# Another order of the instructions in the tanh tiles of a fused transformer kernel

### What does this kernel compute?

```python
x = x + tanh(g_xattn[0]) * attention(layernorm(x), ctx)          # 16 heads, 154 keys
x = x + tanh(g_ffn[0]) * ffn(layernorm(x))
...
def ffn(h):                                       # x is 2 x 1024 x 256
    q = h @ W_q.T
    sim = q . keys                                # 4 heads, 2 x 64 keys, top 8 of each
    scores, indices = top 8 of the 64 sums
    de, ue = down_embed[indices], up_embed[indices]
    w = silu((h . de) * softmax(scores))
    return silu(h @ W_up.T) @ W_down.T + w . ue
...
def additive(h, ctx):
    feat = h @ W ; txt = ctx @ Ws
    rho = tanh(txt[:, None, t, :] + feat[:, f, None, :] + b) @ w     # for each f, t
    att = softmax(rho + mask) ; txt_h = att @ ctx
    return tanh(txt_h @ Wcw) * h + tanh(txt_h @ Wcb)
...
x = x + tanh(g_xattn[1]) * additive(layernorm(x), ctx)
x = x + tanh(g_ffn[1]) * top-2 mixture of 8 experts(layernorm(x))
```

### What does the change do?

The instructions stay the same; their order in `front_tanh` changes on three engines. ScalarE does the exponential of the columns (`ffn_exp`) first, the feed-forward tanh (`ffn_up`) behind 16 rows instead of 24, both attention exponentials together behind row 22, and the two large column tanh (`ffn_u`) behind rows 42 and 46 instead of both behind row 50. VectorE begins a tile with the next tile's norm and the first shift of attention scores; the big products over 4096 columns (`ffn_picked`, `ffn_columns`) come later. TensorE does `ffn_up` behind 8 rows instead of 12 and places the rest of the rows otherwise.

```diff
--- before.py
+++ after.py
@@ -676,22 +676,20 @@
             def front_tanh(i, tanh, two):
                 l = i + 2
                 rows = lambda k0, k1: tanh_rows(*tanh, k0, k1)
-                rows(0, 6)
                 ffn_exp(i)
-                rows(6, 24)
+                rows(0, 16)
                 ffn_up(i)
-                rows(24, 30)
+                rows(16, 22)
                 if two:
                     att_exp(l, 0)
-                rows(30, 38)
-                if two:
                     att_exp(l, 1)
+                rows(22, 38)
+                ffn_last(i)
                 rows(38, 42)
-                ffn_last(i)
-                rows(42, 50)
                 ffn_u(i, 0)
+                rows(42, 46)
                 ffn_u(i, 1)
-                rows(50, ROUND)
+                rows(46, ROUND)
 
             for i in range(2):
                 att_exp(i, 0)
@@ -1165,74 +1163,73 @@
 
             def front_tanh(i, u, tanh, one, two, three):
                 j, l, m = i + 1, i + 2, i + 3
-                ffn_picked(i)
-                if two:
-                    att_shift(l, 0)
-                ffn_columns(i)
-                ffn_up(i)
                 if one:
                     ffn_norm(j)
                 if two:
+                    att_shift(l, 0)
+                ffn_picked(i)
+                if one:
+                    ffn_xn(j)
+                ffn_up(i)
+                if two:
                     att_shift(l, 1)
-                ffn_gated(i)
+                ffn_columns(i)
                 if two:
                     att_prob_t(l, 0)
+                    att_prob_t(l, 1)
+                ffn_gated(i)
                 ffn_weigh_last(i)
                 if two:
-                    att_prob_t(l, 1)
-                if one:
-                    ffn_xn(j)
-                ffn_silu(i, 2)
+                    att_prob_t(l, 2)
                 ffn_weigh(i, 0)
                 if two:
-                    att_prob_t(l, 2)
-                ffn_weigh(i, 1)
-                if two:
                     att_prob_t(l, 3)
+                ffn_silu(i, 2)
                 if one:
                     ffn_xn_t(j)
+                ffn_weigh(i, 1)
                 if two:
                     att_prob_t(l, 4)
                 ffn_silu(i, 0)
-                ffn_silu(i, 1)
                 if one:
                     ffn_pq(j)
                 if two:
                     att_o(l)
+                ffn_silu(i, 1)
+                if two:
+                    att_scale(l)
                 ffn_sum(i, 0, False)
                 ffn_sum(i, 1)
                 if two:
-                    att_scale(l)
+                    att_att_t(l)
                 if three:
                     att_norm(m)
-                if two:
-                    att_att_t(l)
                 ffn_w_t(i, 0)
+                if one:
+                    ffn_best(j)
                 if three:
                     att_xn(m)
                 if one:
-                    ffn_best(j)
+                    ffn_grid(j)
+                ffn_w_t(i, 1)
+                if one:
+                    ffn_shift(j)
                 if two:
                     att_add(l)
                 if one:
-                    ffn_grid(j)
-                ffn_w_t(i, 1)
+                    ffn_limits(j)
                 if three:
                     att_xn_t(m)
-                if one:
-                    ffn_shift(j)
-                    ffn_limits(j)
                 ffn_add(i, False)
                 last_norm(i)
                 if one:
                     ffn_row_hits(j)
                 last_xn(i)
+                if three:
+                    att_q(m)
+                last_xn_t(i)
                 if one:
                     ffn_row_limits(j)
-                last_xn_t(i)
-                if three:
-                    att_q(m)
-                if one:
                     ffn_row_least(j)
                 ffn_feat(i, u)
                 rho_round(*tanh)
@@ -1790,59 +1787,57 @@
                 j, l, m = i + 1, i + 2, i + 3
                 one, two, three = not isinstance(i, int) or j < NT, b2 is not None, b3 is not None
                 rows = lambda k0, k1: tanh_rows(*tanh, k0, k1)
-                rows(0, 12)
+                rows(0, 8)
                 ffn_up(i)
-                rows(12, 20)
                 if two:
                     att_scores(l, b2, 1)
-                rows(20, 28)
+                rows(8, 16)
                 ffn_g(i)
-                rows(28, 36)
                 if two:
                     att_prob(l, 0)
                     att_prob(l, 1)
-                ffn_down(i)
+                rows(16, 20)
+                if one:
+                    ffn_turn(j)
+                rows(20, 28)
                 if two:
                     att_prob(l, 2)
-                rows(36, 40)
-                if one:
-                    ffn_turn(j)
-                if two:
                     att_prob(l, 3)
                     att_pv(l, b2, 0)
+                ffn_down(i)
+                rows(28, 40)
+                if two:
                     att_prob(l, 4)
-                rows(40, 44)
-                if two:
                     att_pv(l, b2, 1)
                 if one:
                     ffn_pq(j)
                 if two:
                     att_pv(l, b2, 2)
-                rows(44, 48)
+                    att_pv(l, b2, 3)
+                    att_o(l)
+                rows(40, 48)
                 if two:
-                    att_pv(l, b2, 3)
+                    att_out(l)
                 rows(48, 52)
                 if one:
                     ffn_sims(j)
-                if two:
-                    att_o(l)
-                rows(52, 60)
+                rows(52, 56)
                 ffn_w(i, 0)
                 if two:
-                    att_out(l)
-                rows(60, 64)
-                if two:
                     att_wo(l)
-                rows(64, 68)
                 ffn_w(i, 1)
+                rows(56, 60)
+                ffn_out(i, 0)
+                rows(60, 68)
+                ffn_out(i, 1)
                 if three:
                     att_turn(m)
-                ffn_out(i, 0)
+                rows(68, 72)
                 if three:
                     att_q(m)
-                ffn_out(i, 1)
-                rows(68, ROUND)
+                rows(72, 76)
                 last_turn(i)
+                rows(76, ROUND)
                 ffn_feat(i)
                 if three:
                     att_scores(m, b3, 0)
```

### What did one profiled run look like?

The page is one execution under the profiler, slowest core; times in us unless marked ns, Lnnn a source line. Parts: engine busy times, 40 slices in busy tenths (PEclk is TensorE's granted clock), DMA queues, the critical chain, the costliest instruction groups (busy, mean ns, idle before and its releaser), DMA issues.

```text
span 1532.6 us, 26788 instructions
## 1 busy us (share of the span) xinstructions
PE 1280.5 (84%) x8916; PEld 822.7 (54%) x8917; DVE 1015.6 (66%) x2280; ACT 1049.6 (68%) x1807; POOL 111.7 (7%) x177
## 2 busy tenths in 40 slices
PE   4677777788888888888888887767599999999992
PEld 2456555444544544545435443322266679999991
DVE  3488999889999989999989988656710025121212
ACT  0233343499999799999979999988799973333230
POOL 1000000000000000000000000002220001030004
PEclk9678888699999999999989999866689999999996
DMA  6940000000000000000000000060233344664543
GB/s 217 364 151 0 0 0 0 0 1 3 3 1 3 0 12 3 0 2 2 0 11 2 3 3 3 1 258 30 90 134 125 120 137 164 215 231 173 187 154 116
DMA packets 54266, 111.88 MB, mean 73 GB/s; under 512 B 6952, under 2 KB 42152, under 8 KB 46632
## 3 DMA queue, kind: packets, MB, share of 16 engines
q1 hardware_dynamic: 49528, 101.91, 19.2%
q0 software_dynamic: 3072, 8.39, 1.6%
q10 hardware_dynamic: 1584, 0.53, 0.2%
HBM read 80.04 MB, written 30.67 MB: 72 GB/s over the span
## 4 chain that ended last, share of the span: by engine, by line
DVE 34%; PE 33%; ACT 18%; issue 11%; POOL 2%; DMA 1%; ACTq 0%; DVEq 0%; SPq 0%; POOLq 0%
ACT arena L655 15%; PE pa L1946 8%; PE pf L1965 8%; PE pr L1754 3%; DVE arena L1053 3%; DVE arena L917 2%; DVE arena L1058 2%; DVE arena L1090 2%; DVE arena L1079 2%; PE pf L1740 2%; PE pa L1693 2%; DVE arena L1103 2%; ACT arena L732 1%; DVE arena L920 1%; PE pf L1699 1%
## 5 line engine op out<-in xcount | busy, mean ns | idle before, releaser
L655 ACT ACTIVATE arena<-arena 128x512 f32<-128x512 f32 x1248 | 778.0, 733 | 56.7 <-PE pr L1754 34.9
L1754 PE MATMUL pr<-arena 128*32 128x512 f32 x2496 | 355.6, 658 | 56.0 <-ACT arena L655 53.5
L732 ACT ACTIVATE arena<-pa,arena 128x128 f32<-128x128 f32 x368 | 105.1, 410 | 156.9 <-PE pa L1946 156.4
L1754 PEld LDWEIGHTS pr<-arena 128*32 128x32 f32 x2496 | 64.7, 114 | 222.5 <-ACT arena L655 147.4
L1946 PEld LDWEIGHTS pa<-arena 128*128 128x128 f32 x1472 | 171.9, 193 | 12.8 <-issue 10.1
L1946 PE MATMUL pa<-arena 128*128 128x128 f32 x1472 | 174.7, 277 | 0.6 <-DVE arena L1480 0.6
L1965 PE MATMUL pf<-arena 128*128 x736 | 168.2, 380 | 0.0
L1965 PEld LDWEIGHTS pf<-arena 128*128 128x128 f32 x736 | 135.7, 189 | 27.1 <-issue 9.2
L1480 DVE COPY arena<-pf 128x256 f32<-128x256 f32 x46 | 19.6, 426 | 158.0 <-PE pf L1935 154.7
L1488 DVE TENSOR_TENSOR arena<-pf,arena 128x256 f32<-128x256 f32 x46 | 19.6, 426 | 147.5 <-PE pf L1965 145.4
L593 ACT ACTIVATE arena<-arena 128x1232 f32<-128x1232 f32 x32 | 39.2, 1225 | 52.9 <-DVE arena L920 52.8
(11 more groups left out here) (266 smaller groups left out, 1743.4 us busy)
## 6 DMA issues: line engine op xcount, KB each, us to landing
arena<-in_w SPq DMA_DIRECT2D x54, 1024.0 KB, 5.0
rows_d<-arena SPq DMA_DIRECT2D x1, 16640.0 KB, 55.7
arena<-rows_d SPq DMA_DIRECT2D x46, 128.0 KB, 4.1
outs_d<-arena SPq DMA_DIRECT2D x46, 128.0 KB, 2.0
arena<-in_x SPq DMA_DIRECT2D x2, 1024.0 KB, 12.0
out<-arena SPq DMA_DIRECT2D x8, 256.0 KB, 2.4
rho_d<-arena SPq DMA_DIRECT2D x64, 20.0 KB
arena<-rho_d SPq DMA_DIRECT2D x4, 320.0 KB, 3.3
```

The costliest lines, as they stand in the source:

```text
L655: nc.scalar.activation(ring[:, k % RING, :], feat_t[:, u, c, :], ACT.Tanh, bias=col).then_inc(h_ready, 1)
L732: v = nc.scalar.activation(hid_t[par][:, n], hid_acc[:, n], ACT.Gelu_apprx_tanh, bias=bias_up[:, bass.ds(e * FC + f, 1)])
L1754: v = mm(pr[32 * j:32 * j + 32, :], window[:, c, 31 - r:63 - r], ring[:, kk % RING, :], start=r == 0 and c == 0, stop=last)
```

### How fast was the old version?

| | |
|---|---|
| median of 3 runs | 1535.83 us (1534.87 to 1540.24) |
| profiled execution | 1534.48 us, its span 1532.6 us |
| TensorE busy | 1280.5 us (84%) |
| VectorE busy | 1015.6 us (66%) |
| ScalarE busy | 1049.6 us (68%) |
| GpSimd busy | 111.7 us (7%) |
| chain that ended last | VectorE 34%, TensorE 33%, ScalarE 18% |

### Faster or slower?

New time over old: 1.0037, so close to no change.

The changed kernel takes 1541.01 us (median of 20 runs, 1537.55 to 1550.56) against 1538.36 us before (20 runs, 1534.19 to 1540.24): ratio 1.0037, 95% interval 1.0025 to 1.0049. It is a little slower, by about 0.4%, where 15 us of gain were forecast. The medians alone are only 2.65 us apart: six of the changed kernel's 20 runs took 1548.10 to 1550.56 us, the other fourteen 1537.55 to 1543.44.

What follows compares the result with a forecast made beforehand. VectorE was taken to pace ordinary tanh tiles, ScalarE a unit's first tile; gains of 8 us (late unit starts), about 4.5 (ordinary tiles) and about 2.5 (other tiles) sum to 15 us, mostly reaching the end: 1522 us, range 1509 to 1534.

Steps and rivals of the forecast that it cites:

- VectorE should wait about 2.3 us in the first tile of a unit, each late start gives about 4 us.: First tiles of units: VectorE's 7.5 us idle shrinks to about 2.3; two late starts give 8 us together.
- the 5 us of eight rows: ScalarE's feed-forward tanh behind 16 rows instead of 24, at about 0.62 us a row, comes 5 us sooner.
- Up to 3.5 us for the last column's tanh: Unit's first tile: VectorE waits up to 3.5 us for this tanh behind ScalarE's rows, besides 4.6 for the feed-forward tanh.
- The row with ScalarE busy 63.39 of 64.41 us: Tile from 777.59 us, a unit's first: taken to show ScalarE sets its pace while VectorE idles 7.5 us.
- Six ordinary tiles give 0.5 to 1 us each.: Ordinary tanh tiles: about 4.5 us together from smaller gaps, such as ScalarE's 2.64 us wait for TensorE's first rows.
- The way to slower: TensorE parks before consuming rows 40 to 52, the 13-row ring fills, ScalarE stops some 1 us per tile: about 1547 us.
- The first tanh tile and the last three give about 2.5 together.: These four tanh tiles, taken as bound by ScalarE, give about 2.5 us together.

Runs made afterwards that it cites:

- second trace: The changed kernel run once more, unaltered, on the chip where the kernel before took 1539.00 us: 1543.41 us, ratio 1.0035; its profiled execution took 1538.95 us.
- first trace: Profiled execution of the changed kernel among its first 20 runs, the slowest of them: 1550.56 us.

### Why was the prediction wrong?

The forecast was 1522 us, a gain of about 15 us; measured was a ratio of 1.0037 (1.0025 to 1.0049), by that ratio a loss of about 6 us (the medians are 2.65 us apart). The main cause: two of TensorE's new places undo what the new order of ScalarE and VectorE would give. Its feed-forward still stands behind the first 8 tanh rows, which come late in the first tile of a unit, so the wait that was to shrink there stayed; and it stands 2.75 us at the attention output's copy with eight rows behind it, so that VectorE waits longer for the transposed expert weights, 17.7 and 12.8 us in two traces against 7.3. The forecast's sum had no term for either; TensorE's waits stood only in its way to a slower kernel. Either place put right alone makes the kernel faster than the one before: with the feed-forward ahead of the rows 1533.93 us against 1537.73 (ratio 0.9973), with four of the rows ahead of the stand 1534.97 us against 1539.00 (ratio 0.9976). What ScalarE's or VectorE's new order does by itself was not tried.

- **"VectorE should wait about 2.3 us in the first tile of a unit, each late start gives about 4 us."** This step failed. The wait for the feed-forward tanh was 4.4 to 6.2 us in one trace and 5.3 to 6.0 in another, as long as before (4.1 to 6.0), and the three tiles added up to 195.46 and 196.85 us against 194.85. The step looked at how many rows stand ahead of the tanh on ScalarE, and not at what the tanh itself waits for. That is TensorE's feed-forward, behind 8 rows that TensorE gets only as the late ScalarE makes them. In tile 12 of the second trace TensorE waits 2.55 and 1.29 us for them, and the feed-forward behind them takes 5.53 us (granted clock 0.68) instead of the 3.73 us that it takes at a granted clock of 1.00. The kernel before had shown it: behind 24 rows the tanh already waited 0.46 us for TensorE, so fewer rows ahead of it could gain only what TensorE's feed-forward gained. The tanh came 2.8 us sooner and not the 5 us of eight rows. VectorE also reaches the wait 3.5 us sooner, since the 4.4 us product over 4096 columns (`ffn_columns`) now comes after it; that work had filled the time before. With the feed-forward ahead of the rows the waits fell to 2.6 to 3.1 us, near the 2.3 us that were forecast, and the three tiles to 186.20 us; the two late unit starts, tiles 8 and 12, gave 5.9 us of the 8 forecast, under an order that the change didn't have.
- **"Up to 3.5 us for the last column's tanh" in such a tile.** Misread. The row was a sum over 777 to 1010 us, and its 3.5 us lie in tile 15; in tile 12 VectorE waited 4.6 us for the feed-forward tanh and under 0.7 us at any other place. The row with ScalarE busy 63.39 of 64.41 us was cut unluckily too: it starts right behind ScalarE's 8.55 us wait. From mark to mark ScalarE is busy 58.23 us of that tile's 64.33, so it doesn't fill the tile.
- **"Six ordinary tiles give 0.5 to 1 us each."** They gave nothing: 353.68 us before, 357.86 and 355.05 after. VectorE is busy 56.3 to 56.4 of 58.7 us there, which the prediction had; even the tiles in which TensorE's clock stayed up last 58.6 to 58.8 us, against 58.9 us on average before, so there was little to gain. The smaller gaps did not pay: the 2.64 us that ScalarE waited for buffers became waits of 1.4 to 2.6 us for TensorE's feed-forward. Those waits are off the path: with the feed-forward ahead of the first rows they vanished, and the ordinary tiles stayed as long (354.89 us).
- **The way to slower: TensorE parks on the attention output, the ring fills, ScalarE stops 1 us in each of twelve tiles.** Half right. The stand came, 2.75 us in all ten tiles with attention, but ScalarE lost almost nothing to the ring (1.3 and 0.2 us in tiles 4 to 15 against 20.0 before). The cost took another path. TensorE's granted clock fell to 0.50 (1.2 GHz) at the stand or behind it, sixteen row matmuls took up to 3.64 us instead of 1.92, and the transposes behind them came late: VectorE waited 17.7 and 12.8 us for them against 7.3. In the ordinary tiles whose rows ran at full clock it did not wait for them at all. The Trainium skill (TensorE: Matmul & The Clock Gate, section HAM oscillation) describes a kernel in which TensorE waits for data in every round and its clock falls every time. The traces agree in part: over the row matmuls behind the stand the granted clock was 0.50 to 0.67 in 17 of 20 tiles and 1.00 in the other three. The Trainium skill (TensorE: Matmul & The Clock Gate, section What's actually happening) says of a kernel's start that the same kernel runs a different number of matmuls at the low clock from run to run. Here the like shows in mid-kernel: nine and eight of ten tiles were slowed in two executions of one kernel, whose 20 times range from 1537.55 to 1550.56 us.
- **"The first tanh tile and the last three give about 2.5 together."** They gave none: the last three tiles took 168.96 and 165.76 us against 164.05, the first 67.22 and 67.05 against 66.20. The early column tanh removed VectorE's wait for the last column (6.4 us before) and its waits for the feed-forward's final add rose from 2.8 to 7.7 and 6.6 us. The last two of these tiles are paced by ScalarE's rows (busy 52.4 of 54.4 and 53.0 of 54.8 us in the first trace).

The account closes on VectorE: its waits in the twelve tiles rose by 10.5 and 6.0 us in the two traces, and the tiles grew by 9.7 and 5.1 us. How much of the 8.4 us that the four moved rows gave comes from the clock and how much from the shorter queue behind the stand was not separated; in that trace 5.2 of the 6.4 us that the tiles became shorter lie in the first tiles of the units, and why is not shown. With both places put right the kernel took 1531.47 us (ratio 0.9965), and not the sum of the two gains. In its trace the unit starts at tiles 8 and 12 are no shorter than with the feed-forward's place alone, and in four other tiles TensorE's clock fell all the same in the rows right behind the first stand, now 1.89 us, so that most of the work up to the transposes ran at 0.50.

### What carries over to other kernels?

An earlier place in one engine's list gains only if what it waits for comes earlier too: follow the wait back through the other engines' lists, in the tile where it is long, before counting the gain. Where an engine is busy 56 of 59 us, reordering it can only move its waits, and a stand put on an engine that feeds it can become a new one. When a wait is read from a sum over several tiles, look up which tile it is in.

### What was not expected of the hardware?

In this kernel a stand of TensorE of under 3 us was often followed by slow work. Behind 2.75 us without a matmul, the next sixteen row matmuls took over 1.92 us, at a granted clock of 0.50 to 0.67, in nine and eight of ten tiles in the changed kernel's two traces (in ten of these seventeen the granted clock was still 1.00 over the whole stand and fell in the work behind it); behind 1.89 us the next eight took over 1.07 us in four of ten; behind 0.94 to 1.30 us near the same place in the kernel before, the next matmuls lasted the same in all ten tiles. With the feed-forward ahead of the first rows and the stand still at 2.75 us, only five of ten tiles were slowed, so the stand's length alone doesn't decide it; what else does was not found.
